# Layer-norm statistics of a graph layer's output stage: from bn_stats on VectorE to row sums in accumulators and squares summed on ScalarE

### Which function is being tuned?

```python
Q = jax.nn.relu(x @ Wq + bq)
V = x @ Wv + bv
...
out = cosQ @ (cosQ.T @ V) + sinQ @ (sinQ.T @ V)
...
out = _former(Q, V) + _gcn(x, edge_index, Wg, bg) + V
out = _layer_norm(out, gamma, beta)
out = jax.nn.relu(out)
x = _layernorm(x + out, axis=-1)      # no gamma and beta here
```

### What was edited?

The pass that makes a row also sums it in its accumulator (`accum_out`), one small instruction turns the sum into the negated mean, and ScalarE runs `Square` with the negated mean as its bias, summing into an accumulator; the square root then takes the sum with scale 1/512. `bn_stats` and `bn_aggr` of the output stage go. The square's elementwise output goes into two unused slots of `operands`. The semaphore `o_mixed` goes, and TensorE waits for `o_stats1` in its place.

```diff
             def o_root(n, j, which):
+                st = stats[:, j, :]
                 act.wait_ge(s[f"o_stats{which}"], done(n))
-                act.activation(stats[:, j, 2:3], stats[:, j, 1:2], ACT.Sqrt, bias=ln_eps)\
+                act.activation(operands[:, 5 + n % 2, :], stage[:, 2 + j, :], ACT.Square, bias=st[:, 1:2],
+                               accum_out=st[:, 2:3]).then_inc(s[f"o_squared{which}"], 1)
+                act.wait_ge(s[f"o_squared{which}"], n + 1)
+                act.activation(st[:, 2:3], st[:, 2:3], ACT.Sqrt, bias=ln_eps, scale=1.0 / D)\
                     .then_inc(s[f"o_root{which}"], 1)
...
-            def mean_variance(link, j, data):
-                link(dve.bn_stats(bn_parts[:, 0, :], data))
-                return dve.bn_aggr(stats[:, j, 0:2], bn_parts[:, 0, :])
+            def less_mean(link, j, total):
+
+                link(total)
+                return dve.tensor_scalar(stats[:, j, 1:2], stats[:, j, 0:1], -1.0 / D, None, ALU.mult)
...
-                dve.scalar_tensor_tensor(z, banks[4 + 2 * slot][:, :], stats[:, 4 + slot, 5:6], z,
-                                         ALU.mult, ALU.add).then_inc(s["o_mixed"], 1)
-                dve.wait_ge(s["o_mixed"], done(n))
-                mean_variance(link, j, z).then_inc(s["o_stats1"], 1)
+                total = dve.scalar_tensor_tensor(z, banks[4 + 2 * slot][:, :], stats[:, 4 + slot, 5:6], z,
+                                                 ALU.mult, ALU.add, accum_out=stats[:, j, 0:1])
+                less_mean(link, j, total).then_inc(s["o_stats1"], 1)
...
-                link(dve.scalar_tensor_tensor(z, z, st[:, 0:1], bias[:, 0, :], ALU.subtract, ALU.mult))
+                link(dve.scalar_tensor_tensor(z, z, st[:, 1:2], bias[:, 0, :], ALU.add, ALU.mult))
                 link(dve.scalar_tensor_tensor(z, z, st[:, 3:4], bias[:, 1, :], ALU.mult, ALU.add))
                 dve.wait_ge(ox_loaded[j % 2], i * 32 + (j // 2 * 16 + 16))
-                link(dve.scalar_tensor_tensor(z, z, 0.0, stage[:, j % 2, :], ALU.max, ALU.add), True)
-                mean_variance(link, j, z).then_inc(s["o_stats2"], 1)
+                total = dve.scalar_tensor_tensor(z, z, 0.0, stage[:, j % 2, :], ALU.max, ALU.add,
+                                                 accum_out=st[:, 0:1])
+                less_mean(link, j, total).then_inc(s["o_stats2"], 1)
...
-                dve.scalar_tensor_tensor(st[:, 4:5], st[:, 0:1], -1.0, st[:, 3:4], ALU.mult, ALU.mult)\
+                dve.tensor_tensor(st[:, 4:5], st[:, 1:2], st[:, 3:4], ALU.mult)\
                     .then_inc(s["o_final"], 1)
...
-                            pe.wait_ge(s["o_mixed"], freed(n, 2))
+                            pe.wait_ge(s["o_stats1"], freed(n, 2))
```

More of the change, by code:

```diff
@@ L182, in build_layer @@
             "q_kept", "angle_ready", "cos_sin_ready", "m_summed", "m_hi", "moment_ready",
-            "moment_hi", "cs_rounded", "o_products", "o_hi", "o_norm_ready", "o_stats1",
+            "moment_hi", "cs_rounded", "o_products", "o_hi", "o_norm_ready", "o_stats1", "o_squared1", "o_squared2",
             "o_final", "o_scaled2", "dve_chain", "edges_f", "ident_ready", "raw_split",
@@ L188, in build_layer @@
             "extra_split", "gcn_summed", "v_summed", "spread_step", "extremes_turned",
-            "factor_spread", "cs_split", "o_split", "o_normed", "o_mixed", "o_root1", "o_stats2",
+            "factor_spread", "cs_split", "o_split", "o_normed", "o_root1", "o_stats2",
             "o_root2", "variance_linked", "factors_linked", "norm_linked", "mix_linked",
@@ L665, in _ @@
                          "v_kept", "q_biased", "q_stats", "q_scaled", "m_split", "o_split", "o_norm_ready",
-                         "o_stats1", "o_stats2", "o_final", "o_mixed", "chunk_hot"):
+                         "o_stats1", "o_stats2", "o_final", "chunk_hot"):
                 dve.sem_inc(s[name], LEAD)
@@ L994, in o_mix @@
                                               ALU.mult, ALU.add))
-                dve.scalar_tensor_tensor(z, banks[4 + 2 * slot][:, :], stats[:, 4 + slot, 5:6], z,
-                                         ALU.mult, ALU.add).then_inc(s["o_mixed"], 1)
-                dve.wait_ge(s["o_mixed"], done(n))
-                mean_variance(link, j, z).then_inc(s["o_stats1"], 1)
+                total = dve.scalar_tensor_tensor(z, banks[4 + 2 * slot][:, :], stats[:, 4 + slot, 5:6], z,
+                                                 ALU.mult, ALU.add, accum_out=stats[:, j, 0:1])
+                less_mean(link, j, total).then_inc(s["o_stats1"], 1)
             def o_affine(i, n, j):
                 z, st = stage[:, 2 + j, :], stats[:, j, :]
-                link = linked("affine_linked", n, 5)
+                link = linked("affine_linked", n, 4)
                 dve.wait_ge(s["o_root1"], done(n))
                 link(dve.reciprocal(st[:, 3:4], st[:, 2:3]))
-                link(dve.scalar_tensor_tensor(z, z, st[:, 0:1], bias[:, 0, :], ALU.subtract, ALU.mult))
+                link(dve.scalar_tensor_tensor(z, z, st[:, 1:2], bias[:, 0, :], ALU.add, ALU.mult))
                 link(dve.scalar_tensor_tensor(z, z, st[:, 3:4], bias[:, 1, :], ALU.mult, ALU.add))
                 dve.wait_ge(ox_loaded[j % 2], i * 32 + (j // 2 * 16 + 16))
-                link(dve.scalar_tensor_tensor(z, z, 0.0, stage[:, j % 2, :], ALU.max, ALU.add), True)
-                mean_variance(link, j, z).then_inc(s["o_stats2"], 1)
+                total = dve.scalar_tensor_tensor(z, z, 0.0, stage[:, j % 2, :], ALU.max, ALU.add,
+                                                 accum_out=st[:, 0:1])
+                less_mean(link, j, total).then_inc(s["o_stats2"], 1)
             def o_factors(n, j):
```

### What did one profiled run look like?

How to read it: one execution, slowest core, us unless ns; L and a number is a source line. 1 busy time by engine, 2 the same in 40 slices (tenths; PEclk the granted TensorE clock), 3 DMA queues, 4 the chain that set the end, 5 groups by cost and what they waited for, 6 DMA issues and landing times.

```text
span 2031.9 us, 28091 instructions
## 1 busy us (share of the span) xinstructions
PE 1722.0 (85%) x8385; PEld 1373.7 (68%) x8385; DVE 1639.2 (81%) x3589; ACT 879.2 (43%) x1593; POOL 1027.6 (51%) x1105
## 2 busy tenths in 40 slices
PE   3888845999979997899997899797997988897896
PEld 2666633777757775677786677576775766775775
DVE  6888884998868887677886798686897887897997
ACT  1222212555545554455554566464343333333332
POOL 0000005777767776577775678575443443443440
PEclk9999977999989997999998999898988897888888
DMA  4445468999868887577776678686664654664662
GB/s 136 156 163 170 164 247 268 305 309 304 298 212 300 297 293 220 176 238 239 239 228 189 215 230 269 189 253 211 184 189 141 189 183 124 198 194 132 202 190 84
DMA packets 179600, 433.20 MB, mean 213 GB/s; under 512 B 24558, under 2 KB 26218, under 8 KB 179432
## 3 DMA queue, kind: packets, MB, share of 16 engines
q0 software_dynamic: 71120, 233.10, 38.4%
q1 hardware_dynamic: 87180, 159.65, 23.1%
q10 hardware_dynamic: 21132, 38.50, 5.0%
HBM read 354.13 MB, written 77.03 MB: 212 GB/s over the span
## 4 chain that ended last, share of the span: by engine, by line
DVE 38%; PE 34%; DMA 13%; ACT 6%; issue 5%; POOL 1%; SPq 1%; POOLq 1%; DVEq 0%; ACTq 0%
PE bank L1062 7%; PE bank L1063 7%; DMA split<-scaled_g,index_slots 7%; PE bank L1061 7%; PE bank L1140 6%; DVE stage L748 6%; PE bank L1142 5%; DVE split L795 4%; DMA rows<-scaled_g,index_slots 3%; DVE bn_parts L984 3%; DVE rows L795 3%; ACT split L498 2%; DVE stage L745 2%; DMA stage<-values 2%; DVE one_hot L791 2%
## 5 line engine op out<-in xcount | busy, mean ns | idle before, releaser
L430 POOL DMA_INDIRECT split<-scaled_g,index_slots x490 | 530.1, 1082 | 315.3 <-PE bank L1142 194.7
L430 POOL DMA_INDIRECT rows<-scaled_g,index_slots x392 | 416.2, 1062 | 189.1 <-PE bank L1142 96.2
L1140 PE MATMUL bank<-split,one_hot 128*128 128x512 f32 x882 | 386.2, 438 | 135.8 <-DVE split L795 94.2
L498 ACT CAST split<-split 128x512 fp32r<-128x512 f32 x490 | 301.2, 618 | 424.4 <-PE bank L1142 224.0
L795 DVE TENSOR_TENSOR split<-split 128x512 fp32r<-128x512 f32 x490 | 337.3, 688 | 103.1 <-ACT split L498 101.3
L498 ACT CAST split<-rows 128x512 fp32r<-128x512 f32 x392 | 241.0, 618 | 284.4 <-PE bank L1142 230.1
L1061 PE MATMUL bank<-weights,operands 128*128 128x512 f32 x784 | 328.5, 419 | 3.4 <-issue 3.4
L1062 PE MATMUL bank<-weights,operands 128*128 128x512 f32 x784 | 320.5, 409 | 0.0
L1063 PE MATMUL bank<-weights,operands 128*128 128x512 f32 x784 | 318.4, 406 | 0.0
L1140 PEld LDWEIGHTS bank<-split,one_hot 128*128 128x128 f32 x882 | 171.3, 194 | 217.3 <-DVE rows L795 80.5
L791 DVE TENSOR_SCALAR one_hot<-node_id,dst_slots 128x128 fp32r<-128x128 f32 x882 | 252.2, 286 | 69.5 <-POOL dst_slots L419 40.1
(11 more groups left out here) (195 smaller groups left out, 2849.3 us busy)
## 6 DMA issues: line engine op xcount, KB each, us to landing
turned_x<-operands SPq DMA_DIRECT2D x49, 512.0 KB, 3.3
operands<-turned_x SPq DMA_DIRECT2D x49, 512.0 KB, 6.3
stage<-values SPq DMA_DIRECT2D x98, 256.0 KB, 4.3
stage<-in_x SPq DMA_DIRECT2D x96, 256.0 KB, 3.5
scaled_g<-nodes SPq DMA_DIRECT2D x49, 256.0 KB, 3.2
own_rows<-scaled_g SPq DMA_DIRECT2D x49, 256.0 KB, 4.2
values<-stage ACTq DMA_DIRECT2D x49, 256.0 KB, 4.2
combine<-values SPq DMA_DIRECT2D x49, 256.0 KB
```

Source lines behind the costliest of these rows:

```text
L430: pool.indirect_dma_start(out=plain(row_ring[k % RING]), out_offset=None, in_=table, in_offset=bass.IndirectOffsetOnAxis(ap=index_slots[:, ...
L498: act.copy(hi_ring[k % SPLIT], plain(row_ring[k % RING])).then_inc(s["chunk_rounded"], 1)
L1140: pe.matmul(gcn_banks[seq % 2][:, :], one_hot[:, slot, :], hi_ring[slot], start=k == 0, stop=False, skip_group_check=True)
```

### How fast was the old version?

| what | value |
|---|---|
| time, median of 3 (lowest to highest) | 2046.06 us (2039.69 to 2054.72) |
| the profiled execution: its time, its span | 2033.79 us, 2031.9 us |
| granted TensorE clock, mean | 0.922 |
| busy: PE, DVE, ACT, POOL | 1722.0, 1639.2, 879.2, 1027.6 us |
| chain of waits: DVE, PE, DMA, ACT | 38%, 34%, 13%, 6% of the span |
| output stage: first and last bn_stats | 1428.2 us, 2022.4 us |

### Did it help?

Change in run time: -2.5%.

| | before | after |
|---|---|---|
| median (lowest to highest) | 2046.02 us (2028.88 to 2054.72), 10 runs | 1991.67 us (1985.90 to 1996.65), 10 runs |
| the profiled execution: its time, its span | 2033.79, 2031.9 us | 1982.99, 1981.2 us |

The ratio is 0.9748, 95% interval 0.9715 to 0.9781: 54.35 us less, where 40 had been forecast.

What follows compares the result with a forecast made beforehand. VectorE was taken to set the pace in the output stage's even stretches, TensorE near second. Of 62 us freed, four fifths even leaves 50; 10 off for late casts and TensorE gives 40 off 2046: 2006 us, range 1978 to 2042.

Steps and rivals of the forecast that it cites:

- VectorE sets the pace and TensorE is the near second: Output stage, even stretches: VectorE busy 46.90 of 50 us; TensorE shows 47.58, its matmul ends modelled, much of it overlap.
- 1.26 us of VectorE go per tile, 62 us over 49 tiles: Output stage, per tile: statistics and aggregations remove 1.75 us from VectorE, accumulator reads and negated means add 0.49 us.
- the passes keep their speed with an accumulator: VectorE's two row passes per tile take no longer when also summing; the 1.26 us per tile rests on this.
- the strongest way to be slower: Row passes at half speed, 1.4 us per tile, and casts held up 1 us per tile, 49 us: about 2090 us.
- four fifths of the stage is even: Output stage: about four fifths runs without surplus chunks, which leaves 50 us of the 62 us saving.
- in rounds with a surplus chunk saved work returns little: Output stage, 1680 to 1730 us: both engines under 38 us, surplus chunks fetched singly, so saved VectorE work returns little.
- 10 us come off for casts that come late and for TensorE: Output stage: square and root stand ahead of ScalarE's casts, and TensorE is met sooner; 10 us off, leaving 40.
- the first term: VectorE time freed in the output stage: 1.26 us per tile, 62 us over 49 tiles.

### Why the forecast had the right side and sign, and came out 14 us short

**The cause.** The kernel became 54.35 us faster (2046.02 to 1991.67 us) because VectorE, whose program order sets the pace of the output stage, has two statistics passes and two aggregations per tile less to do. This was shown by putting just these passes back on VectorE, with nothing waiting for them and with all else as in the changed kernel: it then took 2044.45 us, against 2044.19 us for the kernel before on the same chip. That kernel kept the shorter hand-off to ScalarE and the squares; the two together were worth nothing without VectorE's time.

**The step that VectorE sets the pace and TensorE is the near second.** This held for the kernel before: VectorE's time put back alone brought its time back. In the changed kernel the two are level, with 36% each of the chain of waits, and VectorE's waits for TensorE to be done with an earlier chunk of edges ("to free a chunk slot") rose from 7.1 to 16.0 us.

**The step that 1.26 us of VectorE go per tile, 62 us over 49 tiles.** By durations this held: 85.9 us of statistics and aggregations went and 23.2 us of accumulator reads and negated means came, 62.7 us net. As the time freed on VectorE it was too small. From the start of the pass that makes a row to the start of the next unrelated instruction the two norms of a tile took 1.61 and 1.62 us before and 0.87 and 0.81 us after, 1.55 us per tile, 76 us in all. The old statistics pass waited for the pass ahead and started 0.03 to 0.10 us after its end; the accumulator read in its place starts 0.07 us before it. The links and the overlap behind these are alike in both kernels. This is the mis-sized term: 62 was taken, 76 was freed.

**The step that the passes keep their speed with an accumulator**, and the strongest way to be slower, that they would run at half speed. They kept it: 751 ns before and after for the one, 691 and 692 ns for the other. The Trainium skill warns of that case ("Vector Engine (DVE) Microarchitecture Reference", section "Points that are easy to get wrong"): "`S2S2D2_STT` with two non-bf16 SBUF sources halves throughput", for want of a read port for the accumulator. The trace does not bear it out for the accumulator here: the residual pass reads two float32 rows from SBUF, and takes 692 ns with an accumulator and 691 to 692 without. The time given for the slower way, 2090 us, is a little low by its own terms: 49 us for late casts and 0.14 us per tile of VectorE on top of 2046 are about 2100.

**The step that four fifths of the stage is even, and that in rounds with a surplus chunk saved work returns little.** (A round handles four node tiles. A surplus chunk holds edges beyond a node tile's eighteen chunks and is fetched by itself, when the last of these is done; 3 of the 12 rounds have one.) The first half was somewhat high: these rounds took 175 of 590 us in the profiled execution before. The second half missed. In the two profiled executions the rounds with a surplus chunk became 3.2 us shorter each, the even ones 3.7 us. A likely reason, not tried by itself, is that the surplus chunk's own trip (index, gather, cast, split, sum) is one piece of such a round, and in the rest of it VectorE sets the pace as elsewhere. With the statistics and aggregations put back on VectorE the surplus rounds became 2.9 us longer each than in the changed kernel and the even ones 4.7. So where 12 us had been struck off for these rounds, they gave 9.6 us.

**The step that 10 us come off for casts that come late and for TensorE.** With the squares left out the kernel took 1981.31 us, so they cost 10.4 us by the medians, for 89 us of ScalarE's time; with four runs, between 1975.81 and 1987.19 us, this may be off by half. With each square done twice it took 2009.84 us, 18.2 us more than the changed kernel for another 89 us. The size was about right for ScalarE alone. TensorE comes on top: without the squares the time was 62.9 us under that of the kernel before on the same chip, of 76 us freed, and VectorE's waits for TensorE to free a chunk slot were then the longest, 23.6 us. That the rest is TensorE's is argued from these waits and was not tried by itself. The chain that ended last does not settle it: TensorE leads it with 43% to VectorE's 32% without the squares, but with 41% to 35% when each is done twice, too.

**The sum.** Forecast were 62 us freed, of which 40 return. By the start-to-start reading 76 were freed, and 54.35 returned by the medians. The 14 us of the miss are thus the first term's: the 22 us that did not return are as many as had been struck off. That these agree is partly luck, as 12 of the 22 had been struck off for the rounds with a surplus chunk, which gave nearly as much each as the others. How the 22 us divide is settled only for the some 10 that the squares cost. The rounds of the single profiled executions show 43.4 us returned between the first tile's mix and the last's, so that what returned is uncertain by some 10 us, the kernel before alone spreading over 26 us.

### What carries over to other kernels?

Price what leaves an in-order engine from start to start in its timeline, from the first instruction that changes to the next one that does not, and not by the sum of durations: a linked instruction starts after the end of the one ahead, an accumulator read before it, and here that was 13 us of 76. Work moved to an engine with room is not free either; here the first 89 us of it cost about a ninth of their length and the next 89 us a fifth, while the pacing engine's waits for what stands behind it in order (the casts) rose. A stretch that looks disturbed may return work too; here rounds with a surplus chunk gave 3.2 us each and even ones 3.7.

### What did the runs show of the hardware?

A VectorE instruction that the next one does not wait for is overlapped: the negated mean lasts 0.15 us, and the following instruction starts 0.07 us after its start. The statistics pass, linked to the mix pass ahead, started 0.03 us after that one's end (1647.62 plus 0.75 against 1648.40), and the accumulator read of a mix pass 0.07 us before it (1635.61 plus 0.75 against 1636.29).

On VectorE the accumulator cost the pass nothing (751 and 692 ns with it, 751 and 691 without), and its read lasted some 82 ns; on ScalarE the read lasted 187 ns. The Trainium skill says that on VectorE such an instruction is two, the pass and an accumulator read ("VectorE: DVE Perf Modes", section "Two Vector instructions with no wait between them"); the trace agrees, with 76 reads behind 76 passes in the stretch from 1540 to 1975 us.

TensorE's mean granted clock over the output stage (between its levels of 1.2 and 2.4 GHz) was 0.87 of full speed before, 0.90 after and 0.86 with the statistics and aggregations put back. Whether it follows the pace or adds to it was not tried.
